# A GNN and mixture-of-experts layer: lower-slot rows gathered earlier, and the second half of the hidden layer transposed one chunk sooner

## What was changed

The lower and the upper slot of each token are told apart (`pair_i`, row 0 the lower), with the weights that go with them (`pair_w`). GpSimd gathers the 10 tiles of lower-slot rows once all tiles up to the end of expert 6 are stored (`low_until`), and the 10 of upper-slot rows once all 27 are. Each gather has a buffer of its own. `y_slots` is filled with zeros at the start, as `x_slots` is. In TensorE's tile program the second half of the hidden layer is transposed behind one chunk of the second layer instead of two.

```diff
-        y_ring = arena[...][:, 0:BACK * D]...
+        y_ring = arena[...][:, 0:TOPK * NT * D]...
@@ gpsimd
             pool.dma_start(x_slots..., zrow...).then_inc(x_zeroed, 16)
+            pool.dma_start(y_slots.rearrange("(t p) d -> p t d", p=P),
+                           zrow.unsqueeze(1).to_broadcast([P, XT_TILES, D])).then_inc(x_zeroed, 16)
...
+            pool.sem_inc(y_stored[1], 16)
             pool.wait_ge(slots_ready, 1)
-            pool.wait_ge(x_zeroed, 16)
+            pool.wait_ge(x_zeroed, 16 * 2)
...
+            def bring_back(c):
+                for t in range(NT):
+                    n = P if t < NT - 1 else TAIL
+                    q = c * NT + t
+                    if q >= BACK:
+                        pool.wait_ge(y_back[q % BACK], 16 * (q // BACK))
+                    g.indirect_dma_start(y_ring[0:n, q, :], None, y_slots,
+                                         bass.IndirectOffsetOnAxis(ap=pair_i[0:n, c, t:t + 1], axis=0)
+                                         ).then_inc(y_back[q % BACK], 16)
+
+            pool.wait_ge(pair_ready, 1)
+            until = [pool.value_load(low_until[0:1, b:b + 1], min_val=16, max_val=16 * XT_TILES) for b in range(2)]
             for b in range(2):
-                pool.wait_ge(y_stored[b], 16 * tiles_of[b])
-            for t in range(NT):
-                n = P if t < NT - 1 else TAIL
-                for c in range(TOPK):
-                    q = (t * TOPK + c) % BACK
-                    if t >= BACK // TOPK:
-                        pool.wait_ge(out_ready, t - BACK // TOPK + 1)
-                    g.indirect_dma_start(y_ring[0:n, q, :], None, y_slots,
-                                         bass.IndirectOffsetOnAxis(ap=slots_i[0:n, c, t:t + 1], axis=0)
-                                         ).then_inc(y_back[q], 16)
+                pool.wait_ge(y_stored[b], until[b])
+                pool.sem_inc(low_turn, 1)
+            bring_back(0)
+            pool.wait_ge(y_stored[0], 16 * ((XT_TILES + 1) // 2))
+            pool.wait_ge(y_stored[1], 16 * (XT_TILES // 2 + 1))
+            bring_back(1)
@@ tensor, expert
-                second(range(0, 2))
+                second(range(0, 1))
                 transpose_hidden(1)
-                second(range(2, 4))
+                second(range(1, 4))
@@ vector, behind the routing
+            dve.wait_ge(wts_ready, 1)
+            v.tensor_tensor(pair_f[:, 0, :], slots_f[:, 0, :], slots_f[:, 1, :], ALU.min)
+            v.tensor_tensor(pair_f[:, 1, :], slots_f[:, 0, :], slots_f[:, 1, :], ALU.max)
+            ...
+            v.tensor_scalar(low_until[:], low_end[:], 1, 4, ALU.arith_shift_right, ALU.logical_shift_left)
+            v.tensor_tensor(pair_w[:], part_w[:, :, 0, :], part_w[:, :, 1, :], ALU.add).then_inc(pair_ready, 1)
@@ vector, at the end
-            dve.wait_ge(wts_ready, 1)
-            for t in range(NT):
-                for c in range(TOPK):
-                    q = (t * TOPK + c) % BACK
+            dve.wait_ge(pair_ready, 2)
+            for c in range(TOPK):
+                for t in range(NT):
+                    q = c * NT + t
...
+                    last = v.scalar_tensor_tensor(x2[0:n, t, :], y_ring[0:n, q, :], pair_w[0:n, c, t:t + 1], x2[0:n, t, :],
+                                                  ALU.mult, ALU.add)
```

More of the change, by code:

```diff
@@ L231, in gnn_moe_kernel @@
         slots_i = sb("slots_i", [P, 2, NT], I32)
+        pair_f = sb("pair_f", [P, 2, NT])
+        pair_i = sb("pair_i", [P, 2, NT], I32)
+        low_end = sb("low_end", [1, 2], I32)
+        low_until = sb("low_until", [1, 2], I32)
+        first_low = sb("first_low", [P, 2, NT])
+        part_w = sb("part_w", [P, 2, 2, NT])
+        pair_w = sb("pair_w", [P, 2, NT])
         et_col = sb("et_col", [P, 1])
@@ L351, in gnn_moe_kernel @@
         y_back = [sem(f"y_back{n}") for n in range(BACK)]
+        pair_ready = sem("pair_ready")
+        low_turn = sem("low_turn")
         at = [tiles_at]
@@ L383, in gnn_moe_kernel @@
         assert at[0] <= tiles_end, (at[0], tiles_end, nc.sbuf_base)
-        y_ring = arena[:].rearrange("p a n -> p (a n)")[:, 0:BACK * D].rearrange("p (s d) -> p s d", s=BACK)
+        y_ring = arena[:].rearrange("p a n -> p (a n)")[:, 0:TOPK * NT * D].rearrange("p (s d) -> p s d", s=TOPK * NT)
         def columns_after(n):
@@ L600, in _ @@
                     split(i, b)
-            tiles_of = [(XT_TILES + 1) // 2, XT_TILES // 2]
-            for b in range(2):
-                pool.wait_ge(y_stored[b], 16 * tiles_of[b])
-            for t in range(NT):
-                n = P if t < NT - 1 else TAIL
-                for c in range(TOPK):
-                    q = (t * TOPK + c) % BACK
-                    if t >= BACK // TOPK:
-                        pool.wait_ge(out_ready, t - BACK // TOPK + 1)
-                    g.indirect_dma_start(y_ring[0:n, q, :], None, y_slots,
-                                         bass.IndirectOffsetOnAxis(ap=slots_i[0:n, c, t:t + 1], axis=0)
-                                         ).then_inc(y_back[q], 16)
+            def bring_back(c):
[9 more added lines that the diff above has]
+            until = [pool.value_load(low_until[0:1, b:b + 1], min_val=16, max_val=16 * XT_TILES) for b in range(2)]
+            for b in range(2):
+                pool.wait_ge(y_stored[b], until[b])
[4 more added lines that the diff above has]
+            bring_back(1)
         @block.scalar
@@ L668, in step_functions @@
                     act.wait_ge(steps_set, 1)
-                    act.wait_ge(x_zeroed, 16)
+                    act.wait_ge(x_zeroed, 16 * 2)
                 at_least(act, oh_used, (batch - 1) * COLS)
@@ L1328, in _ @@
             link(v.tensor_tensor(tile_col[:], tile_col[:], tilecol[:], ALU.add))
-            dve.wait_ge(x_zeroed, 16)
+            dve.wait_ge(x_zeroed, 16 * 2)
             for m in range(4):
@@ L1445, in _ @@
             v.tensor_scalar(x_end_i[:], x_end[0:1, :], 1.0, None, ALU.add).then_inc(et_int, 1)
+            dve.wait_ge(wts_ready, 1)
+            v.tensor_tensor(pair_f[:, 0, :], slots_f[:, 0, :], slots_f[:, 1, :], ALU.min)
+            v.tensor_tensor(pair_f[:, 1, :], slots_f[:, 0, :], slots_f[:, 1, :], ALU.max)
+            v.tensor_tensor(first_low[:, 0, :], slots_f[:, 0, :], slots_f[:, 1, :], ALU.is_lt)
+            link(v.tensor_tensor(first_low[:, 1, :], slots_f[:, 0, :], slots_f[:, 1, :], ALU.is_ge))
+            v.tensor_copy(pair_i[:], pair_f[:]).then_inc(pair_ready, 1)
+            for c in range(TOPK):
+                v.tensor_tensor(part_w[:, c, 0, :], first_low[:, c, :], wts[:, 0, :], ALU.mult)
+                last = v.tensor_tensor(part_w[:, c, 1, :], first_low[:, 1 - c, :], wts[:, 1, :], ALU.mult)
+            for b in range(2):
+                last = v.tensor_scalar(low_end[:, b:b + 1], x_end[0:1, NX - 2:NX - 1], float(b + 1), None, ALU.add)
+            link(last)
+            v.tensor_scalar(low_until[:], low_end[:], 1, 4, ALU.arith_shift_right, ALU.logical_shift_left)
+            v.tensor_tensor(pair_w[:], part_w[:, :, 0, :], part_w[:, :, 1, :], ALU.add).then_inc(pair_ready, 1)
             def rest_rows(sl):
@@ L1475, in expert @@
                 dve.wait_ge(w2_used, sl + 2)
-                at_least(dve, y_stored[b], 16 * cnt)
+                at_least(dve, y_stored[b], 16 * (cnt + b))
                 v.tensor_tensor(y_sb[:, b, :], bank[6 + b][:], b2_row[:, bass.ds(par, 1), :], ALU.add).then_inc(y_copied, 1)
@@ L1488, in _ @@
                 expert(sl, sl % 2, sl // 2)
-            dve.wait_ge(wts_ready, 1)
-            for t in range(NT):
-                for c in range(TOPK):
-                    q = (t * TOPK + c) % BACK
+            dve.wait_ge(pair_ready, 2)
+            for c in range(TOPK):
+                for t in range(NT):
+                    q = c * NT + t
                     n = P if t < NT - 1 else TAIL
[L1496 to L1501, removed]
+                    dve.wait_ge(y_back[q % BACK], 16 * (q // BACK + 1))
+                    last = v.scalar_tensor_tensor(x2[0:n, t, :], y_ring[0:n, q, :], pair_w[0:n, c, t:t + 1], x2[0:n, t, :],
+                                                  ALU.mult, ALU.add)
+                    if c == 1:
+                        last.then_inc(out_ready, 1)
+                if c == 0:
+                    link(last)
 _INS = ["x", "src", "dst", "edge_type", "w_self_t", "w_rel_t", "gnn_bias", "w_q_t", "w_k", "w_v", "w_out", "b_out",
```

## The program it belongs to

```python
xn = _layernorm(x)                                   # x: 1250 x 512, 40000 edges, 8 relations
x = x + gnn(xn, W_self, W_rel, bias, edges, type)    # mean of messages by relation and target
      + mix(xn, w_qkv, w_out, b_out)
h = _layernorm(x)
logits = h @ gate_w + gate_b                         # 8 experts
vals, idx = top_k(logits, 2); w = softmax(vals)      # two different experts for each token
y_e = relu(h @ w1[e] + b1[e]) @ w2[e] + b2[e]        # 512 -> 1024 -> 512
x = x + sum over the two experts of w * y_e
```

## Baseline

| | |
|---|---|
| median of 3 runs | 1301.66 us (1298.19 to 1303.2) |
| profiled execution, its own time | 1298.93 us |
| span of its profile | 1297.1 us |
| PE (TensorE matmul) busy | 1035.4 us, 80% |
| DVE (VectorE) busy | 638.8 us, 49% |
| ACT (ScalarE) busy | 628.2 us, 48% |
| POOL (GpSimd) busy | 547.9 us, 42% |
| chain that ended last | PE 60%, DVE 14%, DMA 9%, issue 6%, POOL 5% |
| gathers of `y_slots` rows, issue to landing | 4.7 us median, 20 of them |
| zero fill of `x_slots` | 6912.0 KB, 27.0 us to landing |

### Its profile

The page is one execution under the profiler, slowest core; times in us unless marked ns, Lnnn a source line. Parts: engine busy times, 40 slices in busy tenths (PEclk is TensorE's granted clock), DMA queues, the critical chain, the costliest instruction groups (busy, mean ns, idle before and its releaser), DMA issues.

```text
span 1297.1 us, 19374 instructions
## 1 busy us (share of the span) xinstructions
PE 1035.4 (80%) x4675; PEld 678.3 (52%) x4676; DVE 638.8 (49%) x1728; ACT 628.2 (48%) x1378; POOL 547.9 (42%) x426
## 2 busy tenths in 40 slices
PE   5989999876666878899997666331999988999980
PEld 4767777633332434444543333211877867787760
DVE  6979777989983111123344556850333232233324
ACT  5744555589986665787778886110111111111100
POOL 2000000000003777777777775264743498365006
PEclk9989999978986999999999999575999998999995
DMA  7462322100006777777776776405351591542007
GB/s 240 170 235 110 138 97 88 74 17 8 17 17 253 211 212 210 212 211 212 210 209 199 210 206 171 154 19 220 139 195 40 194 336 37 195 166 75 33 27 235
DMA packets 75175, 194.62 MB, mean 150 GB/s; under 512 B 9774, under 2 KB 10158, under 8 KB 75092
## 3 DMA queue, kind: packets, MB, share of 16 engines
q0 software_dynamic: 29984, 99.39, 25.6%
q1 hardware_dynamic: 36788, 79.03, 17.2%
q10 hardware_dynamic: 8320, 15.21, 3.3%
HBM read 150.79 MB, written 42.81 MB: 149 GB/s over the span
## 4 chain that ended last, share of the span: by engine, by line
PE 60%; DVE 14%; DMA 9%; issue 6%; POOL 5%; ACT 3%; POOLq 2%; SPq 0%; DVEq 0%; ACTq 0%
PE pair L830 7%; PE pair L832 7%; PE pair L831 7%; PE bank L830 7%; PE bank L832 6%; PE bank L831 6%; DMA work<-h_table,gidx 6%; PE pair L955 4%; DVE work L1342 4%; DVE work L1340 4%; PE pair L956 4%; PE bank L1098 2%; ACT work L719 2%; POOLq L567 2%; POOL work L571 1%
## 5 line engine op out<-in xcount | busy, mean ns | idle before, releaser
L571 POOL DMA_INDIRECT work<-h_table,gidx x313 | 296.1, 946 | 454.9 <-DVE gidx L1362 353.3
L955 PE MATMUL pair<-work 128*128 x392 | 154.0, 393 | 71.8 <-SPq L470 26.4
L801 ACT ACTIVATE hT_hi<-bank 128x512 fp32r<-128x512 f32 x54 | 32.3, 599 | 273.4 <-PE bank L1098 273.4
L717 ACT ACTIVATE dist<-iota_f,ndst 128x128 f32<-128x128 f32 x392 | 153.3, 391 | 22.8 <-PE pair L957 11.5
L719 ACT ACTIVATE work<-dist,ones 128x128 f16<-128x128 f32 x392 | 157.4, 401 | 12.7
L956 PE MATMUL pair<-work 128*128 x392 | 152.6, 389 | 0.0
L584 POOL TENSOR_TENSOR weights<-w_raw,weights 128x4096 fp32r<-128x4096 f32 x16 | 144.0, 9001 | 1.3
L1373 DVE TENSOR_SCALAR count_f<-pair,w_scale 128x1 f32<-128x1 f32 x80 | 17.5, 218 | 252.9 <-PE pair L957 252.8
L955 PEld LDWEIGHTS pair<-work 128*128 128x128 f16 x392 | 38.2, 97 | 175.2 <-issue 166.0
L581 POOL TENSOR_SCALAR weights<-w_raw 128x4096 fp32r<-128x4096 f32 x16 | 58.3, 3645 | 142.2 <-DMA w_raw<-in_w 111.6
L875 PE MATMUL bank<-work 128*128 128x392 bf16 x313 | 74.5, 385 | 48.6 <-DVE work L1342 47.0
(11 more groups left out here) (266 smaller groups left out, 2119.5 us busy)
## 6 DMA issues: line engine op xcount, KB each, us to landing
w_raw<-in_w SPq DMA_DIRECT2D x16, 2048.0 KB, 11.2
h_table<-stage SPq DMA_DIRECT2D x80, 256.0 KB, 2.0
wrel_raw<-in_w_rel_t SPq DMA_DIRECT2D x7, 1024.0 KB, 11.4
x_slots<-work POOLq DMA_DIRECT2D x1, 6912.0 KB, 27.0
xs<-x_slots ACTq DMA_DIRECT2D x27, 256.0 KB, 2.9
y_slots<-y_sb ACTq DMA_DIRECT2D x27, 256.0 KB, 2.0
work<-h_table,gidx POOLq DMA_INDIRECT x313, 3.7
b_row<-in_b SPq DMA_DIRECT2D x8, 512.0 KB, 4.5
```

The lines of the kernel that those rows point to most:

```text
L571: g.indirect_dma_start(msg[:, slot, :], None, h_table, bass.IndirectOffsetOnAxis(ap=gidx[:, t:t + 1], axis=0)).then_inc(gathered[slot], 16)
L717: s.activation(dist[:, t % 2, :], iota_f[:, 1:P + 1], ACT.Square, bias=ndst[:, t:t + 1]).then_inc(dist_ready, 1)
L955: mm(agg[:, one, :], hot, msg[:, bass.ds(slot, 1), 0:D], start=False, stop=False, skip_group_check=True)
```

## On the chip

The edit saved 1.7% of the run time.

The changed kernel takes 1279.74 us, median of four runs (1278.23 to 1280.64), against 1302.33 us of the kernel before (1298.19 to 1303.2). The ratio is 0.9832, 95% interval 0.9819 to 0.9845, so 1.68% or about 22 us less.

What follows compares the result with a forecast made beforehand. GpSimd's row of twenty gathers was taken to set the time at the end, and TensorE the pace in the expert tiles; 1301.66 - 13.1 - 6 + 4 gave about 1286.5 us, range 1279 to 1294.

Steps and rivals of the forecast that it cites:

- ten gathers leave the tail: At the kernel's end, ten of GpSimd's twenty gathers, 1.31 us each, go earlier and hide behind expert tiles: minus 13.1 us.
- The condition: If one or two 12.65 us tiles remain after the second-last expert's are stored, all ten early gathers and their additions hide.
- The transposition: In all 27 expert tiles, transposing the hidden layer's second half three matmuls sooner gains 0.22 us net each: minus 6 us.
- the deduction for the new wait: In each expert tile, a small wait of 0.1 to 0.2 us appears ahead of the transposes, against about 0.3 us gained.
- the second fill, plus 4 us: Near the start, a second zero fill runs into the next 27 us, sharing engines with loads and table stores: plus 4 us.

## Review

### Why the prediction was right, and which step of it failed

The forecast was 1286.5 us with a range of 1279 to 1294; the kernel takes 1279.74 us, only 0.7 us inside the low end of the range. The direction and both mechanisms of the gain held; both terms were too small, and the cost set against them did not appear. All three errors point the same way, so the sum missed by 6.8 us, and the width of the range took that up.

- **Main cause: ten gathers leave the tail.** Said: twenty issues in 26.1 us, 1.31 us each, end the kernel; ten of them hide behind the last expert's tiles; minus 13.1 us. Shown: with the early gathers held back until all tiles were stored, and nothing else changed, the kernel took 1295.53 us instead of 1279.74, and the stretch from the last tile to the end grew from 23.51 to 39.05 us, 14.2 us of it in issues (12.03 to 26.23). Between the traces before and after it shrank by 14.02 us. The forecast divided 26.1 us by twenty; between twenty starts there are nineteen steps, so one is 1.375 us, and ten of them are 13.75 us. The condition was met with room: four tiles (23 to 26) ran behind the last store that the early gathers need, and GpSimd, done with ten gathers, sat idle for 35.8 us. The ten additions hid as well, though not beside these tiles: VectorE did them behind the last tile's result, while the other ten gathers were on their way.
- **The transposition.** Said: a wait of TensorE for the second half's split goes, a smaller one for VectorE's hidden half appears, 0.22 us net per tile, minus 6 us over 27 tiles. Shown: the transposition put back alone made the kernel 7.4 us slower (1287.13 us); put alone into the kernel before it gave 1292.04 us against 1300.99, a ratio of 0.9924. The net per tile is 0.37 us (12.66 to 12.29). What was mis-sized is the deduction for the new wait: it is 0.19 us at the weight load, as estimated, but it delays no matmul, since the step over the transposes is 0.59 us before and after. But the step to tile 12, where GpSimd's splits set the pace, gave back 1.45 us (24.08 to 25.53), which the forecast's "in every one of the 27 tiles" left out; from the result of the first tile to that of the last it comes to 7.67 us.
- **The step that failed: the second fill, plus 4 us.** Said: the first fill cost TensorE 5.5 us, and the second runs on into 27 us where loads and stores share the engines as well. Shown: the second fill alone left the time as it was (ratio 0.9994, interval 0.9981 to 1.0007), and TensorE was busy 30.00 of 30 us beside it, where the first fill had left 24.49. The term took the first fill's loss for a price of the traffic. What stops TensorE is not the traffic but a load of 1024 KB in the same queue ahead of the stores, while a fill slows it: delayed so that it met the next such load, the same fill stopped TensorE for 5.3 us in that stretch and cost 0.52%. As changed, the second fill ends at about 101 us and meets only the first 6 us of the load issued at 94.9 us, which then takes 10.4 us, not 15.9 as beside the first fill. The table's stores from 82 to 112 us take 6.8 us in the median instead of 2.0, and ScalarE waits 2.5 us for them, but TensorE not at all.

Measured terms: minus 14.0, minus 7.7, plus 0: minus 21.7 us, beside 1.68% (about 22 us) of the measured ratio. The first two are from one trace of each kernel, the third from ten runs.

### What to carry to other kernels

Where an engine issues a row of small transfers at the end of a kernel, ask for each of them which producer it really waits for; whatever doesn't need the last tile can be issued in the engine's idle time, and is worth its issue interval, counted from start to start. Moving a step between two waits of a pipelined tile pays until the wait ahead of it outgrows the one removed: here one chunk sooner gave 0.37 us per tile, and two chunks sooner, in its single run, lost 0.29 against the start. Before charging a bulk transfer with what an earlier one cost, look for what the earlier one collided with, and see whether the new one meets it too.

### What the runs showed of the hardware

The same 6912 KB fill cost either nothing or about 0.5%, depending on whether it lay over the whole of a 1024 KB load that had stores queued behind it, where one store took 15.1 us instead of 2.0, or over 6 us of it, where the slowest took 8.5. With the DMA share at 0.85 for 30 us, stores with a median of 6.8 us cost TensorE nothing: behind four buffers ScalarE waited 2.5 us in all.

A standstill of TensorE cost more than its length. With the fill delayed onto the load, TensorE stood still for 5.3 us up to 113.8 us; the granted clock was 0.50 (1.2 GHz) from 112 to 120 us, and one group of small matmuls took 4.94 us instead of 2.89 at the full clock.

GpSimd's gathers of 128 rows were issued every 1.26 us on average while VectorE worked on expert tiles (11.38 us for nine steps), and every 1.34 us at the end (12.03 us), where VectorE's additions run beside them and single issues took up to 1.18 us instead of 0.95.
